# Index columns of one stage's gathers and scatters: moved by SyncE's queue instead of copied by GpSimd

**Trace summary.** How to read it: one execution, slowest core, us unless ns; L and a number is a source line. 1 busy time by engine, 2 the same in 40 slices (tenths; PEclk the granted TensorE clock), 3 DMA queues, 4 the chain that set the end, 5 groups by cost and what they waited for, 6 DMA issues and landing times. The chain is left out here.

```text
span 8052.0 us, 70561 instructions
## 1 busy us (share of the span) xinstructions
PE 3990.2 (50%) x11974; PEld 2137.5 (27%) x11974; DVE 5195.2 (65%) x9194; ACT 2434.9 (30%) x5053; POOL 5439.9 (68%) x5757
## 2 busy tenths in 40 slices
PE   0004444442766666000166666666577766666610
PEld 0001111111333333000144444444334433333300
DVE  6867666664877777797166666666455556555544
ACT  1114333332444444333033333333222222222200
POOL 4777777776677777788777777777554456666645
PEclk9998555555666666555555555555788887777755
DMA  3432222222444444576111111111222222222258
GB/s 99 139 98 71 64 65 66 66 66 69 115 104 99 103 100 102 170 212 166 18 40 42 43 41 42 42 43 43 52 65 64 63 48 41 41 40 40 41 147 243
DMA packets 846543, 647.68 MB, mean 80 GB/s; under 512 B 656112, under 2 KB 684269, under 8 KB 846271
## 3 DMA queue, kind: packets, MB, share of 16 engines
q1 hardware_dynamic: 691399, 463.53, 20.5%
q0 software_dynamic: 150560, 157.85, 9.8%
q10 hardware_dynamic: 4512, 25.60, 1.0%
HBM read 385.69 MB, written 274.56 MB: 82 GB/s over the span
## 5 line engine op out<-in xcount | busy, mean ns | idle before, releaser
L855 POOL DMA_INDIRECT l_rows<-x,l_num x1176 | 1179.6, 1003 | 461.3 <-issue 300.9
L1543 POOL DMA_INDIRECT er_edge_rows<-eat,all_perm x392 | 539.7, 1377 | 144.6 <-issue 131.2
L881 POOL DMA_INDIRECT o<-l_out,l_snum x392 | 463.9, 1183 | 193.6 <-issue 100.6
L855 POOL DMA_INDIRECT l_rows<-in_x,l_num x392 | 463.8, 1183 | 180.9 <-issue 100.4
L881 POOL DMA_INDIRECT x<-l_out,l_snum x392 | 417.8, 1066 | 183.8 <-POOL l_snum L877 92.3
L881 POOL DMA_INDIRECT xh<-l_out,l_snum x392 | 398.1, 1016 | 207.4 <-issue 111.2
L881 POOL DMA_INDIRECT g<-l3b_out,l3b_snum x392 | 401.0, 1023 | 182.0 <-POOL l3b_snum L877 91.5
L855 POOL DMA_INDIRECT l3b_rows<-g_rows,l3b_num x392 | 391.2, 998 | 182.9 <-issue 101.5
L1086 POOL DMA_INDIRECT pre_src_rows<-in_x,all_idx_src x392 | 397.5, 1014 | 163.8 <-issue 130.2
L855 POOL DMA_INDIRECT l3a_rows<-xh,l3a_num x392 | 380.8, 972 | 170.6 <-issue 94.5
L1713 PE MATMUL l_p_ea<-all_ident,l_ea 128*32 128x128 f32 x392 | 98.9, 405 | 706.2 <-ACT l_ea L1628 699.3
(11 more groups left out here) (383 smaller groups left out, 12508.6 us busy)
## 6 DMA issues: line engine op xcount, KB each, us to landing
l_far<-far_d SPq DMA_DIRECT2D x196, 256.0 KB, 3.6
x<-ts_row SPq DMA_DIRECT2D x31, 812.5 KB, 4.5
d_xrow<-x SPq DMA_DIRECT2D x31, 812.5 KB, 4.5
l_far<-far_s SPq DMA_DIRECT2D x98, 256.0 KB, 3.4
o<-l_fill_o SPq DMA_DIRECT2D x97, 256.0 KB
g<-l_fill SPq DMA_DIRECT2D x97, 256.0 KB
xh<-l_fill_h SPq DMA_DIRECT2D x97, 256.0 KB
ts_xin<-in_x SPq DMA_DIRECT2D x31, 800.0 KB, 5.8
```

Of the source, the lines that this page charges most:

```text
L855: pool.indirect_dma_start(self.buf[k.q][:, j, at:at + w], None, table, bass.IndirectOffsetOnAxis(ap=self.num[k.q][:, m, j:j + 1], axis=0)) ...
L881: pool.indirect_dma_start(self.table, bass.IndirectOffsetOnAxis(ap=self.num[k.q][:, j:j + 1], axis=0), self.out[k.q][:, j, 0:self.cols], N ...
L1543: pool.indirect_dma_start(c.edge_rows[:, t, :], None, eat, bass.IndirectOffsetOnAxis(ap=c.perm[:, t:t + 1], axis=0)).then_inc(c.edges_gath ...
```

**Starting point.**

- median of 3 runs: 8048.87 us (8002.39 to 8049.04)
- profiled execution: 8053.71 us, span 8052.0 us
- mean granted TensorE clock: 0.655 of full speed
- busy in the whole span: PE / DVE / ACT / POOL: 50% / 65% / 30% / 68%
- 1400 to 1600 us, inside the first stage: DVE / ACT / POOL busy: 138.02 / 74.84 / 144.41 us of 200

**Reference program.**

```python
h = jnp.maximum(_layernorm(x, axis=-1), 0.0)
# _L0_gnn_ref(h, edge_index, W, att_src, att_dst, bias):
h = x @ W
e = jax.nn.leaky_relu((h @ att_src)[src] + (h @ att_dst)[dst], 0.2)
m = jax.ops.segment_max(e, dst, num_segments=N_NODES)
e = jnp.exp(e - m[dst])
denom = jax.ops.segment_sum(e, dst, num_segments=N_NODES)
alpha = e / (denom[dst] + 1e-16)
out = jax.ops.segment_sum(alpha[:, None] * h[src], dst, num_segments=N_NODES)
x = x + jnp.tanh(out + bias)
```

**Patch.** In the first attention stage alone, both index tiles are filled by transfers on SyncE's queue. Each pass of SyncE's loop now begins with the gather's index columns of the chunk three ahead of the one whose softmax row it loads, then the scatter's index columns of the chunk three behind that one; GpSimd waits for their semaphores instead of copying. The loop of SyncE runs over 7 chunks at a time instead of 3. The other stages keep the copies.

```diff
 class Rows:
-    def __init__(self, s, lists, width):
+    def __init__(self, s, lists, width, fed=False):
...
+        self.num_loaded = [s.sem(f"num_loaded{q}") for q in range(4)]
...
+    def fetch(self, sp, k):
+
+        if not k.round:
+            hold(sp, self.gathered[k.q], self.per * k.r)
+        for m, (_, _, _, lst) in enumerate(self.lists):
+            sp.dma_start(self.num[k.q][:, m, :], lst[:, bass.ds(k.i * TPC, TPC)]).then_inc(self.num_loaded[k.q], 16)
 
     def gather(self, pool, k):
         if not k.round:
             hold(pool, self.rows_free, k.n - 4)
-        for m, (_, _, _, lst) in enumerate(self.lists):
-            pool.tensor_copy(self.num[k.q][:, m, :], lst[:, bass.ds(k.i * TPC, TPC)]).then_inc(self.num_ready, 1)
-        hold(pool, self.num_ready, k.n * len(self.lists))
+        if self.fed:
+            hold(pool, self.num_loaded[k.q], 16 * len(self.lists) * (k.r + 1))
+        else:
+            for m, (_, _, _, lst) in enumerate(self.lists):
+                pool.tensor_copy(self.num[k.q][:, m, :], lst[:, bass.ds(k.i * TPC, TPC)]).then_inc(self.num_ready, 1)
+            hold(pool, self.num_ready, k.n * len(self.lists))
 class Scatter:
...
+    def fetch(self, sp, k):
+
+        if not k.round:
+            hold(sp, self.scattered[k.q], 16 * TPC * k.r)
+        sp.dma_start(self.num[k.q][:], self.lst[:, bass.ds(k.i * TPC, TPC)]).then_inc(self.snum_loaded[k.q], 16)
+
     def scatter(self, pool, k):
-        if not k.round:
-            hold(pool, self.scattered[k.q], 16 * TPC * k.r)
-        pool.tensor_copy(self.num[k.q][:], self.lst[:, bass.ds(k.i * TPC, TPC)]).then_inc(self.snum_ready, 1)
-        hold(pool, self.snum_ready, k.n)
+        if self.fed:
+            hold(pool, self.snum_loaded[k.q], 16 * (k.r + 1))
+        else:
...
         hold(pool, self.out_ready, k.n)
 def conv_gat(nc, c, x, dram, tab1, e1, o1):
-        rows = Rows(s, [(x, D, 0, c.idx_dst)], D)
-        sct = Scatter(s, tab1, POS + D, c.scat_d, c.N)
+        rows = Rows(s, [(x, D, 0, c.idx_dst)], D, True)
+        sct = Scatter(s, tab1, POS + D, c.scat_d, c.N, fed=True)
...
-                def body(k, _, old):
+                def body(*ks):
+                    new, k, old, late = ks[0], ks[3], ks[5], ks[6]
+                    if new:
+                        rows.fetch(sp, new)
+                    if late:
+                        sct.fetch(sp, late)
                     if k:
                         sm.load(sp, k, dram["far_d"])
                         fill_o.store(sp, k)
                     if old:
                         sp.wait_ge(sct.out_ready, old.n)
                         sp.dma_start(edge_rows(e1, old), sct.out[old.q][:, :, POS:POS + D]).then_inc(e_stored[old.q], 16)
-                slots(sp, c.NCH, 2, body)
+                slots(sp, c.NCH, 6, body)
```

More of the change, by code:

```diff
@@ L835 @@
 class Rows:
-    def __init__(self, s, lists, width):
-        self.lists = lists
+    def __init__(self, s, lists, width, fed=False):
+        self.lists, self.fed = lists, fed
         self.buf = [s.sb(f"rows{q}", [P, TPC, width]) for q in range(4)]
@@ L863, with __init__ @@
 class Scatter:
-    def __init__(self, s, table, width, lst, rows, cols=None):
+    def __init__(self, s, table, width, lst, rows, cols=None, fed=False):
+        self.fed = fed
         self.table, self.lst, self.rows, self.cols = table, lst, rows, cols or width
@@ L871, in __init__ @@
         self.snum_ready = s.sem("snum_ready")
+        self.snum_loaded = [s.sem(f"snum_loaded{q}") for q in range(4)]
         self.out_ready = s.sem("out_ready")
+    def fetch(self, sp, k):
+        if not k.round:
+            hold(sp, self.scattered[k.q], 16 * TPC * k.r)
+        sp.dma_start(self.num[k.q][:], self.lst[:, bass.ds(k.i * TPC, TPC)]).then_inc(self.snum_loaded[k.q], 16)
     def scatter(self, pool, k):
-        if not k.round:
-            hold(pool, self.scattered[k.q], 16 * TPC * k.r)
-        pool.tensor_copy(self.num[k.q][:], self.lst[:, bass.ds(k.i * TPC, TPC)]).then_inc(self.snum_ready, 1)
-        hold(pool, self.snum_ready, k.n)
+        if self.fed:
+            hold(pool, self.snum_loaded[k.q], 16 * (k.r + 1))
+        else:
+            if not k.round:
+                hold(pool, self.scattered[k.q], 16 * TPC * k.r)
+            pool.tensor_copy(self.num[k.q][:], self.lst[:, bass.ds(k.i * TPC, TPC)]).then_inc(self.snum_ready, 1)
+            hold(pool, self.snum_ready, k.n)
         hold(pool, self.out_ready, k.n)
```

**Forecast.** GpSimd's queue was taken to bound the first attention stage: 261.8 us removed less 63 us of gaps gives 199 us, less 20 us, so 8049 - 180 = 7869 us, between 7815 and 7935 us 8 times in 10.

**Outcome.** Run time went down by 2.2%.

The kernel with the change takes 7826.22 us (median of 10 runs, 7814.86 to 7903.45), the kernel before 8008.0 us (10 runs, 8000.77 to 8049.04). The ratio is 0.9783, with a 95% interval of 0.9752 to 0.9814: 182 us less by the medians.

A forecast was written before the change was run, and what follows sets the result against it.

The forecast's parts named there:

- The pace: First attention stage: GpSimd's transfers, idle time and copies fill it, 1335 us or 13.6 us a chunk; only 2.0 us waits for another engine.
- The sum: First attention stage, GpSimd: 261.8 us of copies and waits go, 63 us of gaps stay, net 199 us, 2.0 us a chunk.
- gaps that stay: First attention stage, GpSimd: two gaps of 0.32 us a chunk remain between transfers without a copy, 63 us.
- 20 us were taken off: First attention stage: an estimated 20 us lost as GpSimd's transfers meet VectorE more often, its share of a chunk rising.
- The whole kernel: Later stages untouched and starting earlier: 8049 - 180 = 7869 us.
- SyncE's lead: First attention stage: index transfers asked for three chunks ahead on SyncE's queue, so GpSimd was expected to find its indices there.
- The strongest way to the other side: First attention stage: SyncE loses its lead, GpSimd waits 2.45 us per index transfer; adds 216 us, 8265 us; slower chance 0.03.
- The next limit: First attention stage: VectorE, 9.4 us busy a chunk, stays behind GpSimd at about 11.6 us, so the gain isn't cut off.
- SyncE's added transfers: First attention stage: two index transfers of 16 bytes per partition a chunk on SyncE's queue, with no cost counted.

**Why the prediction was right.**

The main cause of the shorter time is that GpSimd's own queue, which sets the pace of the first attention stage, lost the two index copies of each chunk and the waits behind them. Its busy and idle time in the stage fell from 1335.3 to 1137.8 us, by 197.5 us, and the stage's last scatter starts 196.8 us earlier (1752.6 us in place of 1949.4). With the gather's index columns alone moved to SyncE's queue that mark comes 89.8 us earlier, with the scatter's alone 114.7 us, so the halves add up to the whole.

- The pace. The prediction said that GpSimd sets it, because it waits for other engines only 2.0 us in the whole stage while the others wait for it. It holds after the change too: GpSimd's time between transfers is 0.31 us throughout, at 11.6 us a chunk, which is the figure forecast.
- The sum. Forecast to go: 89.0 us of copies and 172.8 us of waits for them, less 63 us for gaps that stay: 199 us. Measured: the copies' 89.0 us, and idle time falling from 364.7 to 240.6 us, by 124.1 (forecast 110): 213 us. Against this stand transfers that got longer, 897.2 us for 881.6, by 15.6 us, where 20 us were taken off. Net 197.5 us measured, 179 us forecast.
- The whole kernel. Forecast 180 us off, measured 182 us off by the medians (8008.0 to 7826.22). The time forecast, 7869 us, is 43 us above the measured one because it started from the 8049 us of the first three runs, and the median of ten is 8008; 8008 - 180 would have been 7828. That 180 and 182 agree so closely is luck: the kernel before has medians of 8008.0, 8050.63 and 8047.95 us in three series, and its last stage, untouched by the change, took between 285.3 and 360.5 us in eight traces, so 197 us in the stage and 182 us in the medians need not agree better than they do. The surer agreement is that of the stage, 179 forecast and 197 measured.
- SyncE's lead. The prediction said that index columns asked for three chunks ahead would be there. GpSimd waited 2.2 us for them in the whole stage. The strongest way to the other side, a wait of 2.45 us for each of 196 index transfers, did not occur.
- The next limit. VectorE was to stay behind GpSimd, at 9.4 us busy a chunk. Its wait for gathered rows went from 227.2 us to 11.5 us, so it is nearer to being the pace, and ScalarE still waits 222.9 us for scatters to land; GpSimd waits for neither.

One step came out in its sum though a premise of it was wrong. The prediction gave SyncE's added transfers no effect of their own and took off 20 us because GpSimd's transfers would meet a busier VectorE more often. Added alone, with the copies left in place and the index transfers going to tiles that nobody reads, they made the stage 50.8 us shorter. Holding SyncE's two large transfers of each chunk (the softmax row and the zero block, 256 KB each) back until the chunk's gather had landed, with no index transfer at all, made it 63.1 us shorter. In both runs GpSimd's waits stayed as they were and its instructions were shorter. In the changed kernel this by-product is worth little: with the large transfers put ahead of the index transfers again, and VectorE waiting 151.3 us for gathered rows in place of 11.5, the last scatter starts only 8.8 us later (the whole took 7885.66 us, and by the traces most of that rise arises in the untouched last stage). So it does not explain the gain, nor are GpSimd's transfers shorter with the change. That they got longer by 15.6 us, near the 20 us taken off, is partly luck, since an order of SyncE's transfers that the prediction left out moves the same lengths by 50 us and more.

**What to carry to other kernels.**

Where a queue that sets the pace copies an operand and then uses it itself, the price is the wait for that copy's completion more than the copy: here 0.82 to 0.96 us of wait in front of each group of transfers, of which 0.31 us would stay without a copy, beside 0.43 to 0.48 us for the copy itself. Making the copy a chunk earlier on the same queue gave 139 us of the 197; handing it to a queue with time to spare, far enough ahead, gave all of it. And a run with the added part alone is worth making even where that part looks free, since it may act by its place in the order of a queue.

**What the runs showed of the hardware.**

How long GpSimd's instructions take goes with the instructions of VectorE that they meet. The same 784 indirect transfers took 827.9 us (SyncE's large transfers held back until the gather had landed), 881.6 us (kernel before), 897.2 us (the change) and 904.5 us (the change with the large transfers issued ahead of the index transfers). In the kernel before, the 252 transfers that start while VectorE runs nothing take 1.00 us on average, and the 50 that start during the scan that makes its running sum (line 783) take 1.61 us. One meeting of a copy, in the run with the gather's columns alone moved to SyncE (start, duration; in order of time):

```profile
1508.53 1.30 DVE L783 TENSOR_TENSOR_SCAN l_sums<-l_ex,l_sums 128x512 f32<-128x512 f32 x1
1508.57 1.22 POOL L899 COPY l_snum<-all_scat_d 128x4 int32 x1
```

The copy of four columns, which takes 0.2 us where it meets nothing, starts 0.04 us behind VectorE's scan and lasts almost as long; in that run the meeting recurs and the mean copy takes 1060 ns. The Trainium skill, "SBUF — State Buffer", section "Summary: rules for kernel authors", states that where a VectorE instruction has two SBUF inputs and a GpSimd instruction reads SBUF, the second to issue is blocked until the first finishes. This trace agrees with that in the main, with 1.22 us beside a scan of 1.30 us; the copy's end, 0.04 us ahead of the scan's, would have to come behind it by that rule.

When a gather lands seems to move such meetings. In the kernel before, SyncE's two 256 KB transfers are issued beside the last gather transfer, and VectorE's first use of the rows comes 3.3 us after that transfer has left GpSimd:

```profile
1509.27 0.95 POOL L855 DMA_INDIRECT l_rows<-in_x,l_num  x1 [0.31 <-issue]
...
1509.52 0.36 SPq L719 DMA_DIRECT2D l_far<-far_d  x1
1510.07 0.33 SPq L1109 DMA_DIRECT2D o<-l_fill_o  x1
...
1513.52 0.42 DVE L656 TENSOR_REDUCE l_n_mean<-l_rows 128x4 f32<-128x256 f32 x1 [2.33 <-DMA l_rows<-in_x,l_num]
```

With the large transfers held back until the gather has landed it comes 1.6 us after:

```profile
1504.44 0.94 POOL L855 DMA_INDIRECT l_rows<-in_x,l_num  x1 [0.30 <-issue]
1505.38 0.64 POOL L877 COPY l_snum<-all_scat_d 128x4 int32 x1
...
1506.93 0.42 DVE L656 TENSOR_REDUCE l_n_mean<-l_rows 128x4 f32<-128x256 f32 x1 [0.57 <-DMA l_rows<-in_x,l_num]
...
1507.29 0.35 SPq L719 DMA_DIRECT2D l_far<-far_d  x1
```

Over all 98 chunks the median of this time is 2.9 us in the kernel before and 1.5 us with the large transfers held back, and of the 784 transfers 15 start during VectorE's running sum in place of 50. That the earlier landing shifts VectorE's instructions against GpSimd's, and so shortens the latter, is inferred from these rows; it was not tried by moving VectorE alone.
